# A linear-attention and mixture-of-experts kernel: a new order in its first two stages, and gate logits from x2 with centred weights

## The chip, the cores and the metric

The kernel runs on one core of a Trainium2 chip. The metric is the time of one execution on the device in microseconds (us); lower is better. TensorE multiplies matrices, VectorE and ScalarE work element by element, GpSimd sends the scattered rows here, and SyncE starts the plain DMA transfers. Each engine takes its instructions strictly in the order of the program and waits on semaphores for the others.

## The reference

Input x has 4096 rows (tokens) of 256. Two layers follow one another, each with a residual:

```python
x = x + attn(layernorm(x));  x = x + moe(layernorm(x))
# attn: q, k, v = x @ W + b;  Q = elu(q) + 1;  K = elu(k) + 1      (8 heads of 32)
#       KV = sum over tokens of K^T v;   out = Q KV / (Q . sum(K) + eps)
# moe:  logits = xf @ gate_w.T  (8 experts);  p = softmax(logits)
#       top 2 experts, their p divided by their sum;
#       out = sum over the two of p * (w2 relu(w1 x + b1) + b2)    (hidden 1024)
```

The sum KV runs over all tokens, so no output row of the attention can be made before the last token's K and v.

## The kernel before

Tokens go in NG = 8 groups of 512 (GT = 4 tiles of 128 rows). There are three stages.

**Stage 1** (slots over the groups). VectorE takes the statistics of group g, refines 1/sqrt(variance) in 12 small steps (`root`) and normalises (`normalise`, L744) into z. TensorE transposes z (`turn`, L1143), ScalarE copies the result out of PSUM into zT (`zt_copy`, L517). For the group before, b = g - 1, TensorE makes K tile by tile (`proj`, L1159 and L1163), the two Q chunks (`q_chunk`, L1179) and the products of phi(K) with z (`add_kv`, L1171), four of them, summed over all groups in PSUM. ScalarE makes the exponentials of K (`k_tile`, L524) and the two passes of a Q chunk (L531, L534); VectorE combines them (`k_fin`, L769; `q_fin`, L750). Beside this the 16 expert weights ("pieces" of 128 x 2048, in BATCHES of 1 or 2 to a group) are made into two fp16 parts: ScalarE squares a piece (`w_square`, L510), TensorE sums the squares over the partitions (`batch_sum`, L1133), VectorE makes a scale in five steps (`w_scale`), ScalarE rounds the high part (`round_piece`, L498, L501), VectorE makes the low part (`low_half`, L711, L714). The sums stand in PSUM bank 0, beside the transposes.

**The boundary.** When the last phi(K) product is done, m_in is copied out, turned by TensorE (`turn_sums`, L1203, L1205), multiplied with the K and V weights (L1220, L1223), and copied into a block-diagonal matrix kv_bd (L568, L851). `slot(i, u)` functions are put in order by `written_out`: each step has a lag in slots.

**Stage 2.** For group g TensorE makes numerators and denominators from Q and kv_bd (`numerators`, L1243). VectorE (`slot2`) divides, adds x into x2 (L904), takes the statistics and `root` steps of g, interleaved with the gate of group g - 1: top 2 of the logits (19 steps of a chain, GS), the softmax weights, the ranks and so the row numbers idx (L965). ScalarE normalises x2 into rows (`normalise2`, L582), TensorE transposes these rows (`turn2`), ScalarE copies (`z2t_copy`, L590), TensorE makes the logits (`logits`, L1260) and later the ranks (`rank`, L1268, L1270). `gap` (L594) is ScalarE's exponential of the difference of the two top logits. GpSimd sends each group's rows to the experts' places by 8 indirect DMAs (`scatter`, L460). After the last group VectorE makes the tables of tiles (`tables`) and the low parts of the last three pieces.

**Stage 3.** 32 pair tiles and 8 single tiles of rows each pass through their expert: `layer1` (L1305), `layer2` (L1321, L1323). Each engine first loads 8 expert numbers from the table into registers. The first rows are split by ScalarE (L628) and VectorE (L1090), then TensorE transposes them (L1335).

## Time and profile before

| | us |
|---|---|
| median of 3 runs (686.19 to 688.08) | 687.65 |
| the profiled execution | 686.52 |
| its span | 684.8 |
| busy: TensorE, VectorE, ScalarE, GpSimd | 591.9, 482.6, 321.0, 184.2 |
| busy share: TensorE, VectorE, ScalarE, GpSimd | 86%, 70%, 47%, 27% |

The page of the profile gives busy times of the engines, a chain of work followed back from the last instruction, and the costliest groups of instructions. The share of an engine over the whole span is a mean over stages which have different limits, so this document cuts the span by stage and reads the timelines of single engines there. A timeline row has the start, the duration from the first start to the last end, the engine and line, the operation, and, in brackets, how long the engine had been idle before and what released it. The granted clock is TensorE's, 1.00 for 2.4 GHz and 0.50 for 1.2 GHz.

### The profile page before, as it was taken

The numbers are of one execution on the slowest core, as the hardware profiler recorded it, in microseconds if no ns is written. First come the engines' busy times: TensorE is split into PE (matmuls) and PEld (weight loads), VectorE is DVE, ScalarE is ACT, GpSimd is POOL, SyncE is SP. The second block draws the span as 40 slices with busy tenths as digits, with TensorE's granted clock in tenths as the row PEclk, the third lists the DMA queues.
The fourth block names the chain that finished last, engine by engine and source line by source line (L and its number), as shares of the span: only waits on it lengthen the run. The fifth ranks groups of instructions, "written<-read, shape, count | busy, mean of one in ns | idle before, by whom it ended". The sixth has DMA issues, their size and how long they took to land.

```text
span 684.8 us, 15183 instructions
## 1 busy us (share of the span) xinstructions
PE 591.9 (86%) x4251; PEld 449.7 (66%) x4252; DVE 482.6 (70%) x1292; ACT 321.0 (47%) x569; POOL 184.2 (27%) x154
## 2 busy tenths in 40 slices
PE   6898978648788416899999999999999999998993
PEld 6665656438576404677777777777777777776771
DVE  6786875388999682576777767677776767776662
ACT  3777786524413132444544444454444445444541
POOL 1000000002777770032231323223132332313212
PEclk9999999755666556999999999999999999999997
DMA  8855614144765334132233322232332322223100
GB/s 303 352 211 224 261 49 149 59 150 134 277 225 196 135 142 151 34 49 50 46 56 56 48 48 43 49 47 54 56 47 48 47 47 37 37 38 48 24 3 1
DMA packets 30151, 68.97 MB, mean 101 GB/s; under 512 B 5409, under 2 KB 16545, under 8 KB 27937
## 3 DMA queue, kind: packets, MB, share of 16 engines
q1 hardware_dynamic: 16672, 51.18, 21.5%
q0 software_dynamic: 13440, 17.32, 14.2%
q8 instruction: 19, 0.31, 0.2%
q14 instruction: 20, 0.16, 0.1%
HBM read 41.40 MB, written 28.13 MB: 102 GB/s over the span
## 4 chain that ended last, share of the span: by engine, by line
PE 57%; DVE 3%; DMA 2%; POOL 2%; issue 2%; ACT 1%; DVEq 0%; SPq 0%; ACTq 0%; POOLq 0%
PE ps L1305 28%; PE ps L1321 17%; PE ps L1323 9%; PE ps L1335 2%; POOL rows_by_expert L460 1%; DMA out<-y,meta 1%; DMA rows_by_expert<-rows,idx 1%; PE ps L1260 1%; ACT zin L618 0%; DVE yv L1053 0%; DVE yu L1050 0%; DMA rin<-rows_by_expert 0%; ACT y L649 0%; PE ps L1143 0%; POOL out L478 0%
## 5 line engine op out<-in xcount | busy, mean ns | idle before, releaser
L1305 PE MATMUL ps<-zin,w_split 128*128 128x256 f16 (+1 forms) x1920 | 204.7, 265 | 4.2 <-ACT zin L618 4.1
L478 POOL DMA_INDIRECT out<-y,meta x72 | 111.8, 1553 | 310.8 <-ACT y L649 297.8
L1305 PEld LDWEIGHTS ps<-zin,w_split 128*128 x1920 | 176.4, 98 | 28.5 <-issue 6.1
L1321 PE MATMUL ps<-w_split,hhi 128*128 x576 | 173.5, 379 | 1.8 <-DVE yv L1053 1.3
L610 ACT ACTIVATE hhi<-hx 128x512 f16<-128x512 f32 (+1 forms) x160 | 93.3, 587 | 124.7 <-DVE hx L1065 124.1
L1065 DVE SCALAR_TENSOR_TENSOR hx<-ps,l_scale,b_scaled 128x512 f32<-128x512 f32 (+1 forms) x160 | 107.6, 692 | 17.1 <-issue 8.8
L460 POOL DMA_INDIRECT rows_by_expert<-rows,idx x64 | 70.1, 1095 | 183.2 <-DVE idx L965 164.3
L1323 PE MATMUL ps<-w_split,hlo 128*128 x576 | 115.2, 273 | 0.0
L1072 DVE SCALAR_TENSOR_TENSOR hlo<-hx,hhi 128x512 f16<-128x512 f32 (+1 forms) x160 | 101.3, 633 | 7.0 <-ACT hhi L610 1.0
L1323 PEld LDWEIGHTS ps<-w_split,hlo 128*128 128x128 f16 x576 | 56.3, 98 | 61.1
L649 ACT ACTIVATE y<-yv,meta 128x256 f32<-128x256 f32 x72 | 36.5, 508 | 97.6 <-DVE yv L1053 93.1
L1050 DVE SCALAR_TENSOR_TENSOR yu<-ps,y_scale,b_sb 128x256 f32<-128x256 f32 x72 | 34.6, 480 | 51.4 <-PE ps L1323 51.4
L1321 PEld LDWEIGHTS ps<-w_split,hhi 128*128 128x128 f16 x576 | 54.9, 98 | 14.1 <-issue 2.3
L1090 DVE TENSOR_TENSOR zsplit<-rin,zsplit 128x512 f16<-128x512 f32 (+1 forms) x40 | 25.6, 639 | 54.8 <-ACT zsplit L628 54.8
L1171 PE MATMUL ps<-z,kf 128*128 128x257 f32 x128 | 35.8, 404 | 6.3 <-DVE kf L769 6.3
L618 ACT ACTIVATE zin<-ps 128x1024 f16<-128x1024 f16 (+1 forms) x40 | 36.8, 921 | 2.0 <-PE ps L1335 2.0
L1053 DVE SCALAR_TENSOR_TENSOR yv<-ps,y_scale,yu 128x256 f32<-128x256 f32 x72 | 34.9, 484 | 2.6
L1243 PE MATMUL ps<-kv_blockdiag,qt_ring 128*128 128x132 f32 x128 | 29.7, 423 | 5.9 <-DVE x L886 5.6
L1163 PE MATMUL ps<-wkv_sb,zT 128*128 128x256 f32 x128 | 34.2, 395 | 0.0
L1260 PE MATMUL ps<-gw_sb,zT 128*128 128x8 f32 x128 | 25.4, 336 | 8.9 <-ACT zT L590 8.9
L1260 PEld LDWEIGHTS ps<-gw_sb,zT 128*128 128x128 f32 x128 | 24.7, 296 | 11.5 <-ACT zT L590 11.5
L1243 PEld LDWEIGHTS ps<-kv_blockdiag,qt_ring 128*128 128x128 f32 x128 | 27.8, 325 | 6.3 <-issue 5.9
(178 smaller groups left out, 620.3 us busy)
## 6 DMA issues: line engine op xcount, KB each, us to landing
w_split<-w SPq DMA_DIRECT2D x14, 1024.0 KB, 7.8
rin<-rows_by_expert SPq DMA_DIRECT2D x32, 272.0 KB, 2.7
x_ring<-x SPq DMA_DIRECT2D x16, 512.0 KB, 4.0
q_transposed<-qt_ring SPq DMA_DIRECT2D x8, 512.0 KB, 2.8
qt_ring<-q_transposed SPq DMA_DIRECT2D x8, 512.0 KB, 5.9
out<-x SPq DMA_DIRECT2D x8, 512.0 KB, 7.3
w_stage<-w SPq DMA_DIRECT2D x2, 1024.0 KB, 6.9
out<-y,meta POOLq DMA_INDIRECT x72, 3.8
```

The lines of the kernel that those rows point to most:

```text
L460: g.indirect_dma_start(out=scratch, out_offset=bass.IndirectOffsetOnAxis(ap=idx[:, r, k, j:j + 1], axis=0), in_=rows[:, r, j], in_offset=N ...
L478: g.indirect_dma_start(out=out, out_offset=bass.IndirectOffsetOnAxis(ap=meta[:, u, h, E:E + 1], axis=0), in_=y[:, u % 2, h], in_offset=Non ...
L610: a.activation(hhi[:, u % 2, 2 * k:2 * k + 2, 0:W], hx[:, k, :, 0:W], ACT.Relu).then_inc(hi_done, 1)
L618: a.activation(zin[:, u % 2, :, 0:W], ps[:, 6 + u % 2].bitcast(F16).rearrange("p (c n) -> p c n", n=TS)[:, :, 0:W], ACT.Copy).then_inc(zin ...
L649: a.activation(y[:, u % 2, h], yv[:, h], ACT.Copy, scale=meta[:, u, h].bitcast(F32)[:, dyn(e)]).then_inc(y_done, 1)
L1065: v.scalar_tensor_tensor(hx[:, k, :, 0:W], ps[:, k].rearrange("p (h n) -> p h n", h=2)[:, :, 0:W], l1_scale[:, dyn(e)], b1s[:, dyn(e), 2 * ...
L1072: v.scalar_tensor_tensor(hlo[:, u % 2, 2 * k:2 * k + 2, 0:W], hx[:, k, :, 0:W], 0.0, hhi[:, u % 2, 2 * k:2 * k + 2, 0:W], ALU.max, ALU.sub ...
L1243: ins = t.matmul(ps[:, 4 + j, f * NHC:(f + 1) * NHC], qt[:, u, f, j * P:(j + 1) * P], kv_bd[:, f], start=True, stop=True)
L1260: ins = t.matmul(ps[:, 2, j * E:(j + 1) * E], zT[:, u, c, j * P:(j + 1) * P], gw_sb[:, c], start=(c == 0), stop=(c == CC - 1))
L1305: ins = t.matmul(ps[:, k, h * TS:h * TS + W], w, zin[:, u % 2, zz, 0:W], start=(n == 0), stop=(n == 3 * CC - 1))
L1321: t.matmul(ps[:, 4 + h], hhi[:, u % 2, c, h * P:(h + 1) * P], both, start=(c == 0), stop=False)
L1323: ins = t.matmul(ps[:, 4 + h, C:2 * C], hlo[:, u % 2, c, h * P:(h + 1) * P], high, start=False, stop=(c == HC - 1))
```

## The change

Stage 1. TensorE makes both Q chunks and the transposes ahead of all four phi(K) products of a slot. ScalarE's slot is rewritten: the exponentials of tiles 0 and 1, one square, Q chunk 0, the exponentials of tiles 2 and 3, all high passes, the zT copy, the second square if there is one, Q chunk 1. VectorE normalises all four tiles in one go, then phi(K) of tiles 2 and 3, both Q chunks and the low halves.

Boundary. The batch sum, b1's sum and two new products (column sums of the gate weights) stand ahead of turn_sums; a square is done earlier, a high pass later. VectorE subtracts the column mean from the gate weights (gw_c).

Stage 2. TensorE transposes x2 itself rather than the normalised rows, and the logits use gw_c. They are thus not yet divided by the standard deviation; the choice of the top 2 doesn't change by that, and the difference of the two is multiplied by rstd in one new step (GS is 20). rstd and shift have two buffers. Scatters wait for the normalised rows too. The last batch's sum and scale move into the last slots, in another PSUM bank. The last three low halves wait until GpSimd has sent everything (all_sent).

```diff
                 pool.wait_ge(row_data, 2 * (n + 1))
+                pool.wait_ge(z2_done, GT * (n + 1))
...
             written_out(NG, [(scatter, 1)])
+            pool.sem_inc(all_sent, 1)
...
+            def slot(g):
+
+                b = g - 1
+                i, u = b // 2, b % 2
+                ahead = BATCHES[g]
+                if b >= 0:
+                    k_tile(i, u, 0)
+                    k_tile(i, u, 1)
+                w_square(ahead[0])
+                if b >= 0:
+                    q_chunk(i, u, 0)
+                    k_tile(i, u, 2)
+                    k_tile(i, u, 3)
+                if b >= 0:
+                    for n in BATCHES[b] if g < NG else BATCHES[b][:1]:
                         round_piece(n)
+                if g < NG:
+                    zt_copy(g // 2, g % 2)
+                for n in ahead[1:]:
                     w_square(n)
+                if b >= 0:
+                    q_chunk(i, u, 1)
...
 -            written_out(NG, [(normalise2, 1), (z2t_copy, 1),
-                             (lambda i, u: w_square(BATCHES[NG + 1][2 * i + u]) if 2 * i + u < len(BATCHES[NG + 1]) else None, 1),
-                             (gap, 1)])
+            written_out(NG, [(z2t_copy, 1), (gap, 2), (normalise2, 1),
+                             (lambda i, u: w_square(BATCHES[NG + 1][2 * i + u]) if 2 * i + u < len(BATCHES[NG + 1]) else None, 1)])
...
                 k_fin(2)
-                if norm:
-                    normalise(z[:, u], xr[:, u], 2, z1)
-                    normalise(z[:, u], xr[:, u], 3, z1)
                 k_fin(3)
-                if kv_on and norm:
-                    low_half(BATCHES[b][0])
+                if g >= 2:
+                    q_fin(g - 2, u, 1)
+                if kv_on:
                     q_fin(b, ub, 0)
-                    for n in BATCHES[b][1:]:
+                    for n in BATCHES[b] if norm else BATCHES[b][:1]:
                         low_half(n)
...
+            v.scalar_tensor_tensor(gw_c[:], gsum.unsqueeze(1).broadcast_to([P, CC, E]), -1.0 / C, gw_sb[:],
+                                   ALU.mult, ALU.add).then_inc(b1_read, 1)
...
-                    if not early(g, 1):
-                        dve.wait_ge(z2_done, GT * g)
+                    if not early(g, 2):
+                        dve.wait_ge(z2_done, GT * (g - 1))
...
                 c(v.tensor_tensor, wts[:, 0], mx[:, 1], mx[:, 0], ALU.subtract)
+                if attend and g == NG - 1:
+                    w_scale(w, NG + 1, 0)
+                c(v.tensor_tensor, wts[:, 0], wts[:, 0], rstd[:, ub], ALU.mult)
+                for k in range(1, 5):
+                    if attend and g == NG - 1:
+                        w_scale(w, NG + 1, k)
...
             v.memset(htmp[:], 0.0).then_inc(tables, 1)
+
+            dve.wait_ge(all_sent, 1)
             for n in BATCHES[NG + 1]:
                 low_half(n)
...
                     batch_sum(g)
-                    add_kv(0)
                     proj(2)
-                    add_kv(1)
                     proj(3)
-                    add_kv(2)
+                    q_chunk(1)
                 else:
-                    add_kv(3)
-                    if g == NG - 1:
-                        turn_sums()
-                    q_chunk(1)
+                    for j in range(GT):
+                        add_kv(j)
...
             def turn2(i, u):
-                turn(rows[:, g % BACK].bitcast(F32), i, u, z2_done, z2t_sb, z2t_psum)
+                pe.wait_ge(x2_done, 2 * i + u + 1)
+                turn(x2[:, u], i, u, None, z2t_sb, z2t_psum)
...
-            written_out(NG, [(turn2, 2), (logits, 2),
-                            (last_sum, 2), (numerators, 0), (rank, 2)])
+            written_out(NG, [(last_sum, 1), (numerators, 0), (turn2, 1), (rank, 2), (logits, 1)])
```

TensorE in a slot of stage 1 (the second group's), before. The K tiles read kbias, then wkv_sb and zT; the Q chunk is the product of zT and wq_sb; z and kf are the phi(K) products; ident and z are the transposes.

```order
L1179 MATMUL ps<-zT,wq_sb 128x512 x2
L1133 MATMUL ps<-am,ones 128x2
L1171 MATMUL ps<-z,kf 128x257 x2
L1159 MATMUL ps<-kbias,ones_b 128x256
L1163 MATMUL ps<-wkv_sb,zT 128x256 x2
L1171 MATMUL ps<-z,kf 128x257 x2
L1159 MATMUL ps<-kbias,ones_b 128x256
L1163 MATMUL ps<-wkv_sb,zT 128x256 x2
L1171 MATMUL ps<-z,kf 128x257 x2
L1143 MATMUL ps<-ident,z 128x128 x8
L1171 MATMUL ps<-z,kf 128x257 x2
L1179 MATMUL ps<-zT,wq_sb 128x512 x2
```

The same place in the changed kernel:

```order
L1192 MATMUL ps<-zT,wq_sb 128x512 x2
L1145 MATMUL ps<-am,ones 128x2
L1172 MATMUL ps<-kbias,ones_b 128x256
L1176 MATMUL ps<-wkv_sb,zT 128x256 x2
L1172 MATMUL ps<-kbias,ones_b 128x256
L1176 MATMUL ps<-wkv_sb,zT 128x256 x2
L1192 MATMUL ps<-zT,wq_sb 128x512 x2
L1156 MATMUL ps<-ident,z 128x128 x8
L1184 MATMUL ps<-z,kf 128x257 x8
```

The four phi(K) products, which stood between the K tiles and around the transposes, now stand last, behind the second Q chunk and the transposes.

ScalarE at the start of the program, before (dump is the square, kexp an exponential of K, qt_ring and qrelu the two Q passes, w_split from wsc a high pass):

```order
L517 ACTIVATE zT<-ps 128x1024
L510 ACTIVATE dump,am<-w_split 128x2048
L524 ACTIVATE kexp<-ps,neg 128x256 x2
L531 ACTIVATE qt_ring<-ps,bq_sb 128x512
L534 ACTIVATE qrelu<-ps,bq_sb 128x512
L524 ACTIVATE kexp<-ps,neg 128x256
L498 ACTIVATE w_split<-w_split,wsc 128x2048
L524 ACTIVATE kexp<-ps,neg 128x256
L517 ACTIVATE zT<-ps 128x1024
```

and in the changed kernel:

```order
L516 ACTIVATE dump,am<-w_split 128x2048
L523 ACTIVATE zT<-ps 128x1024
L530 ACTIVATE kexp<-ps,neg 128x256 x2
L516 ACTIVATE dump,am<-w_split 128x2048
L537 ACTIVATE qt_ring<-ps,bq_sb 128x512
L540 ACTIVATE qrelu<-ps,bq_sb 128x512
L530 ACTIVATE kexp<-ps,neg 128x256 x2
L504 ACTIVATE w_split<-w_split,wsc 128x2048
L523 ACTIVATE zT<-ps 128x1024
```

The first square moved ahead of the first zT copy; in the slot that follows a square moved from the end of the slot to behind the first two exponentials, and the high pass behind all four.

ScalarE in two slots of stage 2, before (wts is the exponential `gap`, rows the normalised rows) and in the changed kernel:

```order
L594 ACTIVATE wts<-wts 128x4
L582 ACTIVATE rows<-x,shift,rstd 128x256 x4
L590 ACTIVATE zT<-ps 128x1024
L594 ACTIVATE wts<-wts 128x4
L582 ACTIVATE rows<-x,shift,rstd 128x256 x4
```

```order
L598 ACTIVATE zT<-ps 128x1024
L602 ACTIVATE wts<-wts 128x4
L590 ACTIVATE rows<-x,shift,rstd 128x256 x4
L598 ACTIVATE zT<-ps 128x1024
L602 ACTIVATE wts<-wts 128x4
```

Before, a slot's zT copy (of the rows just normalised) stood ahead of the exponential of the same group. Now it is that of the next group which stands there, and the normalised rows come last.

## Rows read from the trace of the kernel before

**Rows 1.** The page's chain that ended last, by engine.
```profile
PE 57%; DVE 3%; DMA 2%; POOL 2%; issue 2%; ACT 1%; DVEq 0%; SPq 0%; ACTq 0%; POOLq 0%
```

**Rows 2.** Table by stretch: length, busy us (instructions) per engine, granted clock, DMA.
```profile
12.62:24.58 11.96, 11.96 (x56) 8.71 (x55) 9.48 (x36) 7.75 (x10) 0.00 (x0) 1.00 1.01 402
...
24.58:39.07 14.49, 12.37 (x57) 8.64 (x55) 10.05 (x36) 12.26 (x15) 0.00 (x0) 1.00 0.69 274
...
39.07:52.66 13.59, 12.13 (x57) 8.64 (x56) 12.24 (x38) 9.10 (x13) 0.00 (x0) 1.00 0.59 230
...
52.66:68.79 16.13, 14.01 (x57) 9.82 (x56) 10.19 (x36) 12.37 (x15) 0.00 (x0) 0.89 0.56 209
...
110.45:144.67 34.22, 21.84 (x87) 15.46 (x85) 13.62 (x30) 18.77 (x25) 0.00 (x0) 0.76 0.35 123
...
165.83:243.01 77.18, 53.07 (x277) 46.00 (x277) 66.11 (x346) 27.03 (x44) 58.82 (x56) 0.63 0.56 197
...
262.55:684.80 422.25, 404.11 (x3360) 304.98 (x3360) 287.48 (x504) 189.87 (x391) 111.80 (x72) 0.98 0.26 45
```

**Rows 3.** Timeline of TensorE, stage 1: start, us, what, [idle before and releaser].
```profile
44.43 1.14 PE L1171 MATMUL ps<-z,kf 128*128 128x257 f32 x4 [1.46 <-DVE kf L769]
...
58.06 0.38 PE L1133 MATMUL ps<-am,ones 128*128 128x2 f32 x2 [1.69 <-ACT dump L510]
```

**Rows 4.** Timelines of TensorE, ScalarE and VectorE, between the stages.
```profile
124.99 0.66 PE L1203 MATMUL ps<-ident,z 128*128 128x128 f32 x4 [0.52 <-DVE z L843]
...
126.10 1.98 PE L1179 MATMUL ps<-zT,wq_sb 128*128 128x512 f32 x4
...
130.24 0.83 ACT L568 ACTIVATE kv_blockdiag<-ps 32x33 f32<-32x33 f32 x4 [0.85 <-PE ps L1223]
...
135.09 0.56 PE L1133 MATMUL ps<-am,ones 128*128 128x1 f32 x2 [4.88 <-issue]
...
140.12 2.00 ACT L498 ACTIVATE w_split<-w_split,wsc 128x2048 f16<-128x2048 f32 x1 [5.14 <-DVE wsc L703]
...
142.16 2.35 DVE L711 SCALAR_TENSOR_TENSOR w_split<-w_split,wsc 128x2048 f16<-128x2048 f32 x1 [2.18 <-ACT w_split L498]
```

**Rows 5.** GpSimd's scatters: all 64 (ns min/median/max), and the last group's first.
```profile
L460 POOL DMA_INDIRECT rows_by_expert<-rows,idx x64: 963/969/2135, 165.8 to 254.5; - x64
...
243.01 0.96 POOL L460 DMA_INDIRECT rows_by_expert<-rows,idx  x1 [1.59 <-DVE idx L965]
```

**Rows 6.** Stage 2: VectorE's first wait, all idx steps, one idx step, TensorE's products.
```profile
160.09 0.17 DVE L917 COPY rows<-tok_ids 128x4 int32<-128x4 int32 x1 [1.61 <-PE ps L1260]
...
L965 DVE TENSOR_REDUCE idx<-pos x8: 219/220/222, 164.6 to 241.9; 128x8 int32<-128x64 f32 x8
...
230.16 0.22 DVE L965 TENSOR_REDUCE idx<-pos 128x8 int32<-128x64 f32 x1
...
199.25 3.58 PE L1260 MATMUL ps<-gw_sb,zT 128*128 128x8 f32 x16 [1.11 <-ACT zT L590]
...
202.69 3.65 PE L1243 MATMUL ps<-kv_blockdiag,qt_ring 128*128 128x132 f32 x15
```

**Rows 7.** Timeline of ScalarE at the start.
```profile
10.47 1.02 ACT L517 ACTIVATE zT<-ps 128x1024 f32<-128x1024 f32 x1 [7.19 <-PE ps L1143]
...
12.83 1.91 ACT L510 ACTIVATE dump<-w_split 128x2048 bf16<-128x2048 f32 x1 [1.33 <-DMA w_split<-w]
```

**Rows 8.** Timeline of VectorE, stage 1: phi(K) of tile 0, normalise of two tiles.
```profile
30.33 0.42 DVE L769 SCALAR_TENSOR_TENSOR kf<-kexp,ps 128x256 f32<-128x256 f32 x1 [3.38 <-ACT kexp L524]
...
33.41 0.74 DVE L744 TENSOR_SCALAR z<-x_ring,mean_var,rstd 128x256 f32<-128x256 f32 x2
```

**Rows 9.** Timelines of VectorE and TensorE before the expert stage.
```profile
248.70 0.07 DVE L1038 MEMSET htmp<- 128x16 f32 x1
...
254.98 1.46 PE L1120 MATMUL ps<-w_split,tri 128*128 128x512 f16 x3 [14.34 <-issue]
...
262.55 0.69 DVE L1090 TENSOR_TENSOR zsplit<-rin,zsplit 128x512 f16<-128x512 f32 x1 [6.96 <-ACT zsplit L628]
```

More of the change, by code:

```diff
@@ L564, in _ @@
             act.wait_ge(params_in, 16 * NPARAM)
-            written_out(NG, [(kq_side, 1), (zt_copy, 0), (rest, 1), (lambda i, u: squares(2 * i + u), 0)])
+            for g in range(NG + 1):
+                slot(g)
+            act.wait_ge(kv_sum, GT * NG)
+            a.activation(m_in[:, 0], ps[:, MBANK[0], 0:C + 1], ACT.Copy).then_inc(m_sb, 1)
+            act.wait_ge(mt_psum, 1)
+            a.activation(m_turned[:], ps[:, KBANK[0]].rearrange("p (c n) -> p c n", n=C), ACT.Copy).then_inc(mt_sb, 1)
             act.wait_ge(kv_all, 2)
@@ L571, in _ @@
                 round_piece(n)
-            squares(NG)
             for n in BATCHES[NG]:
@@ L582, in normalise2 @@
                     a.activation(rows[:, g % BACK, j, 0:C].bitcast(F32), x2[:, u, j], ACT.Identity,
-                                 bias=shift[:, j:j + 1], scale=rstd[:, j:j + 1]).then_inc(z2_done, 1)
+                                 bias=shift[:, u, j:j + 1], scale=rstd[:, u, j:j + 1]).then_inc(z2_done, 1)
             def z2t_copy(i, u):
@@ L843, in _ @@
             v.tensor_copy(m_in[:, 1], ps[:, MBANK[1], 0:C + 1]).then_inc(m_sb, 1)
-            low_half(BATCHES[NG - 1][0])
+            q_fin(NG - 1, (NG - 1) % 2, 1)
+            w, _ = chain(wscale_s, 4 * NG)
+            for k in range(3):
+                w_scale(w, NG, k)
             dve.wait_ge(mt_psum, 1)
             v.tensor_copy(ksum, ps[0:1, KBANK[1], 0:C]).then_inc(mt_sb, 1)
-            q_fin(NG - 1, (NG - 1) % 2, 0)
-            w, _ = chain(wscale_s, 4 * NG)
+            for k in range(3, 5):
+                w_scale(w, NG, k)
             dve.wait_ge(kv_all, 1)
@@ L971, in _ @@
             dve.wait_ge(q_done, CC * NG)
-            w, _ = chain(wscale_s, 4 * (NG + 1))
-            for k in range(5):
-                w_scale(w, NG + 1, k)
             dve.wait_ge(wscale, NB)
@@ L1214, in _ @@
             written_out(NG, [(lambda i, u: project(i, u, 0), 1), (turn1, 0), (lambda i, u: project(i, u, 1), 1)])
+            pe.wait_ge(h_steps, 1)
+            for c in range(CC):
+                t.matmul(gsum, ones32[:], gw_sb[:, c], start=(c == 0), stop=(c == CC - 1))
+            t.matmul(b1sum, ones32[:], b1max[:], start=True, stop=True).then_inc(b1_all, 1)
+            batch_sum(NG)
+            turn_sums()
             pe.wait_ge(mt_sb, 2)
```

115 lines of the change are left out of this document (46 added, 69 removed).

## The prediction

> **What bounds the kernel now.** I read first the chain that ended last [rows 1]: it is TensorE's by 57%, nearly all in the expert stage. The table by stretch [rows 2] then divides the 684.8 us. Its last row, 422.25 us, is the expert stage with TensorE busy for 404.11: the change leaves it alone, and I take it over unchanged. What can move is the 262.55 us ahead of it, in four parts.
>
> Stage 1, 12.62 to 110.45, is seven slots. The first has no wait and takes 11.96 us, all of it TensorE; the others take 13.59 or 14.49 (three more rows repeat these), and one takes 16.13 at a granted clock of 0.89. [Rows 3] show what TensorE waits for: 1.46 us for phi(K) in a slot with one square ahead of the exponentials, 1.69 for the second square in a slot with two, and then once more for phi(K). So the queue of ScalarE sets the slot: squares stand ahead of the exponentials that VectorE needs for phi(K), and phi(K)'s products stand ahead of TensorE's other work.
>
> The boundary, 110.45 to 144.67, is 34.22 us with TensorE busy for 21.84 at 0.76. [Rows 4] give its line of events.
>
> Stage 2 is not TensorE's: of the 77.18 us from the first scatter to the first of the last group, GpSimd is busy for 58.82 in 56 scatters and, with (77.18 - 58.82 - 1.59)/55 = 0.30 us between two of them, never idle but for 1.59 us before 243.01 [rows 2, 5]. VectorE is busy for 66.11. Its slots take (230.16 - 164.6)/6 = 10.93 us [rows 6], and GpSimd's eight scatters (243.01 - 1.59 - 165.83)/7 = 10.80. These two run side by side, and TensorE and ScalarE have room.
>
> The end, 243.01 to 262.55, is eight scatters, their landing, and the load of the first rows.
>
> **The start: +3.2 us.** ScalarE's new order puts the first square ahead of the copy of zT that the first K product needs. The square starts at 12.83, when its weight has landed, and holds the engine for 2.0 us; the copy of 1.02 us then ends at 15.85 [rows 7], where the product started at 12.62 [rows 2]. Nothing hides this. If the weight came first, the loss would be 0; if it came later, each us is lost.
>
> **Seven slots: -13.8 us.** Now TensorE does four K tiles, both Q chunks, the transposes of the next group and then all eight phi(K) products. The exponentials 0 and 1 stand first on ScalarE, so phi(K) has over 6 us before its products. No work is added, so the slot without waits is the first one's 11.96 us; I take 12.0, 84.0 in all against 97.83. What could be late next? VectorE: its busy time over a pair of slots is 10.05 + 12.24, or 11.1 a slot [rows 2]. With two low halves it ends some 1.4 us late, and the next slot, with one, makes that good. In such a slot phi(K) 0 comes at 3.2 us after the slot's start and K tile 2 needs it at 3.9; normalise, which ends 4.4 us after phi(K) 0 (3.08 to its start, then four passes of 0.35 [rows 8]), ends at 7.6, just when the transposes want it. ScalarE has about 10.8 us of work (two to three passes of 1.9 to 2.1, one copy, four exponentials, four Q passes), and its zT copy, even behind two high passes, ends 0.5 us before the next K product. So three engines fit in 12.0, two of them with under 1 us to spare. The ends are 11.96, which gives -14.1, and 13.0 if half of the old waits stay ((13.59 + 14.49)/2 - 11.96 = 2.1 a slot), which gives -6.8.
>
> The slow stretch in the old slot of 16.13 costs 1.64 against its like of 14.49 [rows 2]. The same waits stood in two other slots, at a clock of 1.00, so a row cannot tell whether it comes back; I leave it out of the new sum, and it is +1.6 at the upper end. The Trainium skill (TensorE: Matmul & The Clock Gate, What's actually happening) has it that the array runs throttled unless activity releases it: by that rule a stage 1 without waits has no slow stretch, the sum is as I made it, and one like the old trace's would make it 1.6 worse.
>
> **The boundary: -10.3 us.** The last group's Q chunk moves ahead of its products, a square and TensorE's sums move off the path, and one of two rounded pieces stays behind. Counted from the last group's first K product: products end at 11.1 (the 12.0 of a slot less the transposes). The two new matmuls for the gate column sums, b1's and the batch sum stand before turn_sums; these are four fp32 matmuls of width 8 or 1, and one took 0.56 us at a low clock [rows 4], with its successor beginning 0.4 us after it: 0.9 us, bounds 0.5 and 1.7. From turn_sums to the last copy of the block diagonal took 124.99 to 131.07 = 6.1, with a Q product of 1.98 in it that is gone [rows 4]: 4.2 to 6.1, I take 4.9, since turn and copies must still hand over: 16.9. Numerators follow and hide. ScalarE then makes two high passes of 1.9 to 2.0, ending at 20.8, VectorE the last low half of 2.35 [rows 4] and two memsets: 23.4, and 0.5 for handovers, 23.9 against 34.22. Where did the 10 us go? Old, the batch sum waited for a square at 135.09 and everything behind it, scale, high pass at 140.12 and low half at 142.16, came after [rows 4]. The centred weights cost VectorE 0.2 while it waits for ScalarE: nothing. The new end of this part is VectorE's, not the numerators', which have 3 us of cover.
>
> **Stage 2 to the last group: +0.1 us.** To the first scatter: old 21.16. VectorE waited 1.61 us for the first logits [rows 6]; now the transposes read x2 and not the normalised rows, so these logits are some 4 us earlier. But the softmax's exponential now stands behind the next group's zT copy on ScalarE, and that waits on TensorE through numerators (3.87), logits (3.58) and transposes. At those low-clock durations [rows 6] the exponential comes 1.3 us after VectorE wants it, so nearly all of the 1.61 is given back; at the full clock none is. I take 20.7, bounds 19.8 and 21.2. Then the period: VectorE gains one product of gap by rstd, 0.2 us, for 10.93 + 0.2 = 11.13, above GpSimd's 10.80, so VectorE is the bound: 6 x 11.13, the five scale steps of the last batch now inside the last slot 0.8, and eight scatters 10.2 = 77.8 against 77.18. The bound below is GpSimd alone, 75.6 + 0.3. Above: the loop rank, logits, numerators, transposes, copy, exponential is 11.4 us at low-clock durations, and msum to the next slot's end another 11.1, two periods in all, so 11.24 a slot and +0.7. Together -0.5 + 0.6.
>
> **The end: +1.2 us.** VectorE now holds the three last low halves until the last scatter is sent. Gain: the last scatters took up to 2.135 us against a median of 0.969 while these passes ran [rows 5]; eight undisturbed ones take 9.9 us. Loss: the passes, 3 x 2.3, then run after it, to 16.8. Both VectorE and ScalarE then still load eight registers from the table. TensorE's eight took from the end of the tables, 248.77, to 254.98 [rows 9], 6.2 us. ScalarE's last high pass waits for the first low half, and VectorE's loads can start when that pass is done, at 14.4: 20.6, against 19.54 for the first low rows [rows 9]. I take 20.7. If loads cost VectorE nothing the landing of the rows decides, about 18.3; if they start only behind the last pass it is 23.0. So -1.3 to +3.5.
>
> **Sum.** +3.2 - 13.8 - 10.3 + 0.1 + 1.2 = -19.6 us. The profiled execution took 686.52 us around its span of 684.8, and so 666.9; the median of the runs shown, 687.65, lies 1.13 above it, so I name 668.0.
>
> **Rivals.** (a) *Stage 1 keeps half of its waits.* VectorE's margin at K tile 2 and at the transposes is under 1 us, and I have counted no handover twice. At 13.0 a slot: +7.0, 675. For it: VectorE's 12.24 in a two-piece slot. Against it: the pair's mean of 11.1. Chance 0.17. (b) *Stage 2 is paced by the loop through ScalarE's queue*, exponential behind copy: with TensorE at the low clock throughout and a handover in each of six steps a slot takes 11.9, +5 in all, 673. Chance 0.13. (c) *Better than the sum*: stage 2 at GpSimd's own pace, the exponential never late, register loads hidden: -1.9 - 0.9 - 2.0, 663. Chance 0.10. (d) *Slower than before*: the same loop as (b). VectorE would wait in each slot for the exponential, and the 19.6 us are gone if a slot takes 11.13 + 19.6/7 = 13.9 us, which needs TensorE's part of two periods 5.6 us longer than the low-clock rows give. The copy could only be that late if numerators had to wait for their q or x loads. 689 or more; chance 0.02. (e) *The clock*: a low stretch as in the slot of 16.13 in several slots, say five of them, +8: 676. Chance 0.05. The forecast, 664.5 to 671, has 0.53.
>
> The range of 8 in 10 takes in the forecast, (c) from 662.5 and (a) and (b) up to 675.5. A run-to-run difference of under 0.3% (2.1 us) cannot be told from no change; nearly all cases lie far beyond it: faster 0.96, within 0.3% 0.02, slower 0.02.
>
> **What would show it.** In the new profile: first K product near 15.9; slots of 12.0 without TensorE waits; the first denominators of stage 2 near 124; first scatter near 144, idx steps of 11.1 apart; last eight scatters of 0.97 each, starting near 222; VectorE's first zsplit near 243; the rest 422 us. It is wrong if slots alternate (VectorE), if ScalarE's exponential in stage 2 ends after msum, or if the expert stage moves at all.

## The result and the profile after

| | before | after |
|---|---|---|
| median, us (lowest to highest) | 687.87 (686.19 to 689.58) | 665.21 (664.54 to 666.19) |
| profiled execution, its span | 686.52, 684.8 | 666.19, 664.4 |

The ratio is 0.967, with a 95% interval of 0.9653 to 0.9687. The time lies 2.8 us below the forecast of 668.0 and inside the range.

I cut the span of after at the events that cut it before, and set the two beside each other:

| stretch | before | after | moved | predicted |
|---|---|---|---|---|
| start to first K product | 12.62 | 15.87 | +3.25 | +3.2 |
| seven slots of stage 1 | 97.83 | 84.82 | -13.0 | -13.8 |
| boundary, to the first denominators | 34.22 | 23.38 | -10.8 | -10.3 |
| to the first scatter | 21.16 | 19.67 | -1.5 | -0.5 |
| first to last group's first scatter | 77.18 | 77.16 | 0.0 | +0.6 |
| to VectorE's first zsplit | 19.54 | 19.66 | +0.1 | +1.2 |
| expert stage | 422.25 | 423.84 | +1.6 | 0 |
| sum | 684.8 | 664.4 | -20.4 | -19.6 |

The table by stretch of after has the same columns as [rows 2]: length, then busy us and instructions of TensorE, its weight loads, VectorE, ScalarE and GpSimd, then the granted clock.

```profile
15.87:29.77 13.90, 13.90 (x54) 10.21 (x55) 9.21 (x34) 10.10 (x13) 0.00 (x0) 0.85 0.92 359
29.77:41.59 11.82, 11.82 (x56) 8.73 (x55) 10.00 (x34) 10.93 (x15) 0.00 (x0) 1.00 0.51 186
...
100.69:124.07 23.38, 17.04 (x91) 12.85 (x89) 13.81 (x30) 14.12 (x21) 0.00 (x0) 0.96 0.52 180
...
143.74:220.90 77.16, 48.02 (x261) 45.81 (x261) 69.50 (x369) 25.88 (x43) 59.16 (x56) 0.61 0.58 199
...
240.56:664.40 423.84, 405.41 (x3360) 305.20 (x3360) 287.41 (x504) 189.91 (x391) 111.80 (x72) 0.98 0.27 46
```

From the second slot on TensorE is busy for the whole slot at the full clock, 11.82 us where [rows 2] had 13.59 to 16.13; the other five such slots are as long. The first slot is as full, but took 13.90 at a clock of 0.85. The expert stage has the instructions it had and is 1.6 us longer.

The timelines of ScalarE and then of TensorE at the start, which answer to [rows 7]:

```profile
12.91 1.91 ACT L516 ACTIVATE dump<-w_split 128x2048 bf16<-128x2048 f32 x1 [9.62 <-DMA w_split<-w]
...
14.81 1.00 ACT L523 ACTIVATE zT<-ps 128x1024 f32<-128x1024 f32 x1
```

```profile
15.87 2.07 PE L1176 MATMUL ps<-wkv_sb,zT 128*128 128x256 f32 x4 [3.09 <-ACT zT L523]
...
17.95 1.91 PE L1176 MATMUL ps<-wkv_sb,zT 128*128 128x256 f32 x4
```

The copy now waits for a square that itself waits for its weight. That costs 3.25 us, as predicted. What the prediction did not see is behind it: a row of four K products takes 2.07 us and the next 1.91, where such a row takes 1.03 at the full clock.

At the end of the boundary VectorE's timeline, against [rows 4]:

```profile
119.30 2.35 DVE L721 SCALAR_TENSOR_TENSOR w_split<-w_split,wsc 128x2048 f16<-128x2048 f32 x1 [2.82 <-ACT w_split L507]
121.57 2.35 DVE L718 SCALAR_TENSOR_TENSOR w_split<-w_split,wsc 128x2048 f16<-128x2048 f32 x1
...
124.07 0.19 DVE L900 TENSOR_SCALAR den<-ps 128x32 f32<-128x32 f32 x1
```

Its two low halves follow ScalarE's high pass by a wait, and then the denominators come at once: the path ends on VectorE, as forecast.

Between there and the first scatter, ScalarE's and GpSimd's timelines:

```profile
139.00 1.02 ACT L598 ACTIVATE zT<-ps 128x1024 f32<-128x1024 f32 x1 [3.10 <-PE ps L1156]
140.49 0.21 ACT L602 ACTIVATE wts<-wts 128x4 f32<-128x4 f32 x1 [0.46 <-DVE wts L679]
```

```profile
143.74 1.15 POOL L465 DMA_INDIRECT rows_by_expert<-rows,idx  x1 [140.63 <-DVE idx L978]
...
210.73 0.96 POOL L465 DMA_INDIRECT rows_by_expert<-rows,idx  x1 [1.09 <-DVE idx L978]
```

The copy is done before VectorE's wts, and the exponential is not late: ScalarE waited 0.46 us for VectorE, not the other way round. Between 143.74 and 210.73 no scatter waits for anything but the 0.30 us of issue (0.45 once).

VectorE and GpSimd at the end of stage 2, against [rows 9] and [rows 5]:

```profile
223.15 0.07 DVE L1048 MEMSET htmp<- 128x16 f32 x1
223.23 2.35 DVE L721 SCALAR_TENSOR_TENSOR w_split<-w_split,wsc 128x2048 f16<-128x2048 f32 x1
...
240.56 0.69 DVE L1102 TENSOR_TENSOR zsplit<-rin,zsplit 128x512 f16<-128x512 f32 x1 [10.45 <-ACT zsplit L635]
```

```profile
223.70 2.72 POOL L465 DMA_INDIRECT rows_by_expert<-rows,idx  x1 [0.30 <-issue]
226.73 1.95 POOL L465 DMA_INDIRECT rows_by_expert<-rows,idx  x1 [0.31 <-issue]
228.98 1.96 POOL L465 DMA_INDIRECT rows_by_expert<-rows,idx  x1 [0.30 <-issue]
...
233.80 0.97 POOL L465 DMA_INDIRECT rows_by_expert<-rows,idx  x1 [0.30 <-issue]
```

The wait for all_sent held nothing back. The first low half began 0.08 us after the memset, 10.6 us before the last scatter, and three scatters beside the three passes took twice their time, as before the change.

Last, TensorE into the expert stage, after and then before:

```profile
229.31 4.02 PE L1132 MATMUL ps<-w_split,tri 128*128 128x512 f16 x9 [14.09 <-issue]
241.30 1.03 PE L1347 MATMUL ps<-ident,zsplit 128*128 128x128 f16 x8 [7.98 <-DVE zsplit L1102]
243.65 7.82 PE L1317 MATMUL ps<-zin,w_split 128*128 128x256 f16 x48 [1.31 <-ACT zin L625]
...
254.08 7.08 PE L1317 MATMUL ps<-zin,w_split 128*128 128x256 f16 x48 [2.17 <-ACT zin L625]
```

```profile
263.30 1.04 PE L1335 MATMUL ps<-ident,zsplit 128*128 128x128 f16 x8 [4.78 <-DVE zsplit L1090]
265.64 8.28 PE L1305 MATMUL ps<-zin,w_split 128*128 128x256 f16 x48 [1.31 <-ACT zin L618]
...
276.54 5.41 PE L1305 MATMUL ps<-zin,w_split 128*128 128x256 f16 x48 [2.17 <-ACT zin L618]
```

The first tile was slow before the change too, 8.28 us for 7.82 now; the second took 5.41 and takes 7.08. From the first tile's start to the third's it is 22.99 us for 21.79: 1.2 of the 1.6 us. The other 0.4 lies behind the third tile's start, 0.3 of it behind the last tile's (20.69 us to the end for 20.39).

### The profile page after: what moved, and what is told of

Its sections match the earlier page's. It is cut to its first block, busy times and chain, and to the rows that moved or that the text cites. A ratio compares the mean times of both kernels' runs of the same rounds, so it can differ in the third digit from the quotient of the medians.

```text
span 664.4 us, 15210 instructions
## 1 busy us (share of the span) xinstructions
PE 580.9 (87%) x4255; PEld 447.8 (67%) x4256; DVE 482.8 (73%) x1301; ACT 320.4 (48%) x569; POOL 185.0 (28%) x154
## 4 chain that ended last, share of the span: by engine, by line
PE 58%; POOL 3%; DVE 3%; DMA 2%; issue 2%; ACT 1%; SPq 0%; DVEq 0%; POOLq 0%; ACTq 0%
PE ps L1317 28%; PE ps L1333 18%; PE ps L1335 9%; POOL rows_by_expert L465 3%; PE ps L1347 2%; DMA out<-y,meta 1%; ACT zin L625 0%; DVE yv L1065 0%; DVE yu L1062 0%; DMA rin<-rows_by_expert 0%; DMA rows_by_expert<-rows,idx 0%; DVE hx L1077 0%; ACT y L656 0%; POOL out L484 0%; DVE zsplit L1102 0%
## 5 line engine op out<-in xcount | busy, mean ns | idle before, releaser
L1077 DVE SCALAR_TENSOR_TENSOR hx<-ps,l_scale,b_scaled 128x512 f32<-128x512 f32 (+1 forms) x160 | 107.6, 692 | 19.5 <-PE ps L1317 10.6
L516 ACT ACTIVATE dump<-w_split 128x2048 bf16<-128x2048 f32 x14 | 26.6, 1901 | 9.6 <-DMA w_split<-w 9.6
L1347 PE MATMUL ps<-ident,zsplit 128*128 128x128 f16 x288 | 23.1, 222 | 9.3 <-DVE zsplit L1102 9.3
L598 ACT ACTIVATE zT<-ps 128x1024 f32<-128x1024 f32 x8 | 8.2, 1023 | 47.4 <-PE ps L1156 47.4
```

The source lines that it names most:

```text
L1077: v.scalar_tensor_tensor(hx[:, k, :, 0:W], ps[:, k].rearrange("p (h n) -> p h n", h=2)[:, :, 0:W], l1_scale[:, dyn(e)], b1s[:, dyn(e), 2 * ...
L1347: ins = t.transpose(ps[:, 6 + u % 2].bitcast(F16)[:, c * TS + h * P:c * TS + (h + 1) * P], zsplit[:, u % 2, h, c * P:(c + 1) * P], ident16[:])
```

## The experiments

All are edits of the changed kernel unless said otherwise. The kernel before ran beside each, on three chips: 687.96 for e1 to e4, 687.54 for e5 to e8, 686.47 for e9 to e11. Beside after's own runs it was 687.87, so experiments are best set against after by their ratios.

**e1: stage 1 alone.** The changed order of stage 1, boundary and start stays; the gate from x2, the scatters' and low halves' waits, the gap multiply and the last batch's steps go back. Core of the edit:

```diff
-                pool.wait_ge(z2_done, GT * (n + 1))
-            dve.wait_ge(all_sent, 1)
-                c(v.tensor_tensor, wts[:, 0], wts[:, 0], rstd[:, ub], ALU.mult)
-            written_out(NG, [(last_sum, 1), (numerators, 0), (turn2, 1), (rank, 2), (logits, 1)])
+            written_out(NG, [(turn2, 2), (logits, 2),
+                            (last_sum, 2), (numerators, 0), (rank, 2)])
```

> The changed kernel with everything of stage 2 and the end put back as before: logits from the normalised rows, raw gate weights, old order of ScalarE and TensorE there, low halves without the wait. Theory (the ledger of the two traces): the gate part is worth only the 1.5 us between the first denominators and the first scatter, since GpSimd's scatters and VectorE's slot of 10.93 pace the rest: 665.2 + 1.5 = 666.7 us, with 21.1 us from denominators to first scatter and 77.2 to the last group's. Rival: the gate part takes waits out of every slot of stage 2, at least 0.5 us each: 669 or more, and 80 us or more between these scatters.

Measured: 666.79 (666.21 to 666.82), ratio 0.9694 (0.9678 to 0.971), span 665.1. The old wait for the first logits is back, on VectorE's timeline:

```profile
140.10 0.17 DVE L923 COPY rows<-tok_ids 128x4 int32<-128x4 int32 x1 [1.61 <-PE ps L1267]
```

From the first denominators (124.69) it takes 21.15 us to the first scatter, 76.94 to the last group's, 19.11 to zsplit and 423.2 to the end: 540.4, where after has 19.67 + 77.16 + 19.66 + 423.84 = 540.3. So the gate part gains 1.5 us at the first scatter and hands it back in three later places. Nearly the whole gain is the order of stage 1 and of the boundary. The medians differ by 1.6 us, of which the spans show 0.7, and that 0.7 lies ahead of the first K product (16.59 against 15.87); the rest is between executions, and the two intervals overlap. So the 666.7 that I had expected was met by the later first product and the spread between executions, not by the gate part.

**e2: TensorE's old order in stage 1**, all else new.

```diff
                     batch_sum(g)
+                    add_kv(0)
                     proj(2)
+                    add_kv(1)
                     proj(3)
-                    q_chunk(1)
+                    add_kv(2)
                 else:
-                    for j in range(GT):
-                        add_kv(j)
+                    add_kv(3)
+                    q_chunk(1)
```

> The changed kernel with TensorE's order in stage 1 as before (phi(K) products between the K tiles and around the transposes, second Q chunk last); ScalarE's and VectorE's order stay new. Theory: the waits left because ScalarE's queue was put in another order; TensorE's own order is a smaller part. phi(K) 2 now comes after all four normalise passes, at 7.0 us in a slot and 8.3 in one that VectorE begins late, and TensorE would want it at 7.5: about 0.8 us in every second slot, and 1.7 us for the Q chunk in the boundary: 665.2 + 3 + 1.7 = 670 us. Rival: phi(K) products last is what removes the waits: slots of 13 us or more again, 674 us or more.

Measured: 673.2 (673.12 to 674.47), ratio 0.9796 (0.9777 to 0.9814), span 671.5. My 670 was too low. Stage 1's slots are 14.64 and then 12.88 and 12.75 in turn, and the boundary is 25.0. TensorE's timeline shows two waits:

```profile
42.32 1.13 PE L1176 MATMUL ps<-wkv_sb,zT 128*128 128x256 f32 x4 [0.82 <-ACT zT L523]
...
50.53 1.13 PE L1184 MATMUL ps<-z,kf 128*128 128x257 f32 x4 [0.27 <-DVE kf L776]
```

So phi(K) last in the slot is worth about 1 us a slot and 1.6 at the boundary, 8 of the 24 us. The rest is, by difference, ScalarE's and VectorE's new orders and the work moved at the boundary; no run has these apart. The wait for phi(K) that I had expected is 0.27 us; the larger one, 0.82, is for ScalarE's copy, which stands behind the later transposes. The waits do not make up the whole us of a slot: the busy time is longer too, 12.06 and 12.43 us for 11.82.

**e3: the first copy ahead of the first square.**

```diff
+                if g == 0:
+                    zt_copy(0, 0)
                 w_square(ahead[0])
...
-                if g < NG:
+                if 0 < g < NG:
                     zt_copy(g // 2, g % 2)
```

> The changed kernel with the first zT copy ahead of the first square on ScalarE, as it was before the change; nothing else. Theory: the first K product starts at 12.6 instead of 15.87 us, 3.2 us, and TensorE is idle for 2.2 instead of 5.3 us before it, so that the low clock of the first slot (13.80 us against 11.82 for the others) does not come: 1.9 us more. 665.2 - 5.1 = 660.1 us. Rival: the clock has nothing to do with that idle time, and only 3.2 us come back: 662.0. Second rival: the squares are late then and their lateness is handed on: 664 or more.

Measured: 661.12 (659.8 to 661.42), ratio 0.9608 (0.959 to 0.9626), span 659.7. The first K product is at 12.80, so 3.1 of the 3.25 us come back. But the first slot was to fall to 11.9 and did not, as the table by stretch shows:

```profile
12.80:26.31 13.51, 13.51 (x56) 9.63 (x56) 10.72 (x39) 11.28 (x16) 0.00 (x0) 0.87 1.01 412
26.31:38.13 11.82, 11.82 (x57) 8.73 (x56) 10.00 (x34) 10.93 (x15) 0.00 (x0) 1.00 0.63 237
```

TensorE had still been idle for 2.24 us ahead of it. Whether idle time causes the low clock stayed open and went to e5 and e9.

**e4: a hold that holds.** GpSimd signals all_sent with an instruction of its engine, instead of with a bare step of the semaphore.

```diff
-            pool.sem_inc(all_sent, 1)
+            g.memset(sent_flag[:], 0.0).then_inc(all_sent, 1)
```

> The changed kernel, in which GpSimd reports that all is sent by a memset of its own behind the last scatter, not by a bare semaphore step: the three last low halves then truly wait. In the changed kernel they began at 223.23 us, 0.08 us after the tables and with six of the last eight scatters still to come. Theory as in the prediction: eight scatters of 0.97 us, low halves after them, and VectorE's eight register loads behind these: the first low rows 20.7 us after the last group's first scatter instead of 19.65, so 665.2 + 1.0 = 666.2 us. Rival: register loads cost VectorE little, the rows' landing decides, and the shorter scatters are a gain: about 662.5 us.

Measured: 664.74 (663.39 to 666.0), ratio 0.9666 (0.9643 to 0.9688), span 663.1. VectorE:

```profile
230.23 2.35 DVE L722 SCALAR_TENSOR_TENSOR w_split<-w_split,wsc 128x2048 f16<-128x2048 f32 x1 [7.98 <-POOL sent_flag L471]
...
234.76 2.35 DVE L722 SCALAR_TENSOR_TENSOR w_split<-w_stage,wsc,w_split 128x2048 f16<-128x2048 f32 x1
240.24 0.69 DVE L1103 TENSOR_TENSOR zsplit<-rin,zsplit 128x512 f16<-128x512 f32 x1 [3.14 <-issue]
```

Now the passes wait 7.98 us, and of the last eight scatters the first takes 1.23 us and the others 0.97. The last group's first scatter is at 219.93, so zsplit comes after 20.31 us, where after has 19.66: both effects of the prediction exist, shorter scatters and later passes, and they cancel within 0.7 us. The time cannot be told from that of after.

**e5 and e9: TensorE kept busy at the start.** Ninety products into an unused bank fill its idle time. In e5 they stood in a function that runs twice, so they also ran inside the first slot; e9 has them once.

```diff
                 if early(g, 1):
+                    if part == 0:
+                        keep_warm(tri[:], 7, 90)
                     pe.wait_ge(params_in, 16 * NPARAM)
```

> Ninety products of 128 columns into an unused bank are put on TensorE between its last transposes and its first K product, where the changed kernel leaves it idle from about 10 to 15.9 us. Theory A: the granted clock of 0.50 to 0.85 at 16 to 22 us comes from that idle time, so with the filler the first slot takes 11.9 us as the other six do, not 13.9, and the time is 665.2 - 2 = 663.3. Rival B: the first slot's low clock has another cause (before the change an idle of 2.2 us did not lower it, and with the first copy moved ahead an idle of 2.3 us did): the slot still takes 13.5 or more and the time is 665 to 666. The day the first weight lands moves both by up to 1 us, so the slot's length decides, not the time.

> The filler of 90 products stands once, ahead of the first K product (in the run before, it also stood in the middle of the first slot, where it took 5.0 us at 23.6 us). Theory (the low clock of the first slot comes from TensorE's idle time before it): the granted clock is 1.00 from 9 to 27 us, the first slot takes 11.9 us instead of 13.9, and the time is 665.2 - 2.0 = 663.2, within 1 for the day the first weight lands. Rival (the filler only lengthens what stands before, or the slot is held by something else): slot 13.5 or more, time 665 or above.

Measured: e5 668.09 (667.52 to 669.02), ratio 0.972 (0.9697 to 0.9743), span 665.8; e9 664.12 (662.33 to 664.55), ratio 0.9663 (0.9642 to 0.9685), span 662.2. The tables by stretch, e5 and then e9:

```profile
15.35:32.25 16.90, 16.90 (x147) 13.80 (x145) 9.53 (x35) 10.71 (x14) 0.00 (x0) 1.00 0.89 360
```

```profile
10.00:16.02 6.02, 5.41 (x94) 5.17 (x93) 3.97 (x15) 2.91 (x3) 0.00 (x0) 1.00 1.01 393
16.02:27.94 11.92, 11.92 (x55) 8.84 (x55) 9.26 (x34) 10.03 (x14) 0.00 (x0) 1.00 1.01 404
```

In e5 the second set ran from 23.59 to 28.61, and 16.90 - 5.02 = 11.88; the second set is what puts its time above after's. In e9 the slot is 11.92, at a clock of 1.00. With TensorE kept busy ahead of it the low clock is gone, so it came from the idle time there, and it costs 2.0 us. The ratio of e9 does not show it beside that of after, as their intervals overlap; the slot and the span do.

**e6 and e10: the same at the end.** e6 has 40 warm-up products instead of 9 ahead of the expert stage. e10 has 46, and six in the first tile's wait for zin:

```diff
-            keep_warm(w1s[:, 0, 0, 0:4].rearrange("p m n -> p (m n)"), 7, 9)
+            keep_warm(w1s[:, 0, 0, 0:4].rearrange("p m n -> p (m n)"), 7, 46)
...
                 if early(j, 1):
                     pe.wait_ge(wlo, 2 * NG)
+                    keep_warm(w1s[:, 0, 0, 0:4].rearrange("p m n -> p (m n)"), 7, 6)
```

> The warm-up products ahead of the expert stage are 40 instead of 9, which fills the 8 us in which TensorE is idle before the first token tile. Theory A: the 1.6 us that the expert stage lost comes from the low clock in its first two tiles (0.63 and 0.84 of full speed in two stretches of 11 us, against 0.59 and 1.00 before the change); with the filler the first two tiles run at full clock, take about 5.4 us each for 7.8 and 7.1, and since 7 us of TensorE is saved the time falls by 2 to 4 us, to 661 to 663. Rival B: the first tiles wait on something else (the first gathered rows, VectorE's steps), the tiles are shorter only in the records and the time stays at 665. Rival C: the filler runs over the moment at which the first tile is ready (at the low clock 40 products take up to 17 us), and the time rises by up to 4 us.

> 46 warm-up products instead of 9 ahead of the expert stage, and 6 more between the first transposes and the first tile, where TensorE waited 1.31 us for ScalarE's copy. Theory A (any idle stretch of about 2 us here is followed by a low clock, so filling both gives the first tile its full clock): the first tile takes 5.4 to 6 us instead of 7.8 to 8.3, the second 5.4, and the time is 665.2 - 3.5 = 661.7, within 1. Rival B (the first tile is slow for another reason, such as its first weights): the first tile stays near 8, and the time is 664 to 665, as with 40 products.

Measured: e6 664.71 (664.53 to 665.29), ratio 0.9665 (0.9644 to 0.9687), span 663.4; e10 663.39 (662.67 to 664.2), ratio 0.966 (0.9642 to 0.9678), span 661.5. TensorE's timeline of e6, then of e10:

```profile
229.73 10.29 PE L1132 MATMUL ps<-w_split,tri 128*128 128x512 f16 x40 [14.09 <-issue]
241.86 0.62 PE L1347 MATMUL ps<-ident,zsplit 128*128 128x128 f16 x8 [1.84 <-DVE zsplit L1102]
243.79 8.34 PE L1317 MATMUL ps<-zin,w_split 128*128 128x256 f16 x48 [1.31 <-ACT zin L625]
...
254.74 5.41 PE L1317 MATMUL ps<-zin,w_split 128*128 128x256 f16 x48 [2.17 <-ACT zin L625]
```

```profile
230.51 11.69 PE L1132 MATMUL ps<-w_split,tri 128*128 128x512 f16 x46 [14.08 <-issue]
242.68 0.62 PE L1348 MATMUL ps<-ident,zsplit 128*128 128x128 f16 x8 [0.47 <-DVE zsplit L1102]
243.34 1.47 PE L1132 MATMUL ps<-w_split,tri 128*128 128x512 f16 x6
244.64 5.40 PE L1318 MATMUL ps<-zin,w_split 128*128 128x256 f16 x48
...
252.66 5.41 PE L1318 MATMUL ps<-zin,w_split 128*128 128x256 f16 x48 [2.17 <-ACT zin L625]
```

In e6 the first tile is slow and the second fast, as in the kernel before, after idle times of 1.84 and 1.31 us. With these filled too, e10's first two tiles take 5.40 and 5.41. Counted from the last group's first scatter to the end, after takes 664.4 - 220.90 = 443.5 us, e6 663.4 - 221.34 = 442.1, e10 661.5 - 222.15 = 439.35. From the first tile's start to the third's e10 takes 18.91 us, after 22.99 and the kernel before 21.79: the low clock cost 4.1 us in after and 2.9 before. That after's longer idle time made the difference of the two is not shown, and other runs speak against it. e3, whose end is after's to the letter:

```profile
237.72 1.03 PE L1349 MATMUL ps<-ident,zsplit 128*128 128x128 f16 x8 [8.31 <-DVE zsplit L1104]
240.22 8.17 PE L1319 MATMUL ps<-zin,w_split 128*128 128x256 f16 x48 [1.47 <-ACT zin L627]
...
251.00 5.41 PE L1319 MATMUL ps<-zin,w_split 128*128 128x256 f16 x48 [2.17 <-ACT zin L627]
```

It has the longer idle time and takes 21.67 us to the third tile, e5 21.81 with 8.29 us of idle; e1, with the old end and 4.04 us of idle, takes 22.53. So how much of the two tiles runs slowly differs from run to run, and after's 1.2 us lie within that. The 0.4 us behind the third tile stay in e10. In e6 and e10 the first slot took 14.64 and 14.95 us, longer than after's 13.90, which hides part of the gain in the time.

**e7: ScalarE's exponential ahead of its copy in stage 2.**

```diff
-            written_out(NG, [(z2t_copy, 1), (gap, 2), (normalise2, 1),
+            written_out(NG, [(gap, 2), (z2t_copy, 1), (normalise2, 1),
```

> In stage 2 ScalarE takes the exp of a group's gap ahead of the copy of the next group's turned rows, as a test of the rival in which stage 2 is paced by a loop through ScalarE's queue. Theory: the slot of stage 2 is set by GpSimd and VectorE, which are both near 11 us a slot, so the distance from the first to the last group's first scatter stays at 77.2 within 0.4 and the time at 665.2 within 1. Rival (the loop): the slot follows the order on ScalarE; with exp ahead, the copy is late by what exp waits, logits with it, and the distance moves by 0.5 us a slot or more in either direction, 3.5 us over seven slots.

Measured: 665.77 (664.76 to 665.86), ratio 0.9682 (0.966 to 0.9704). First to last group's first scatter: 142.48 to 219.62, 77.14 us, against 77.16. The loop through ScalarE's queue does not pace stage 2, and rivals (b) and (d) fall.

**e8: the residual add cut to 8 of 256 columns**, to see what paces stage 2. The other 248 columns of x2 lack their residual, so its output is another one.

```diff
-                    v.tensor_tensor(x2[:, u], x2[:, u], xr[:, u], ALU.add).then_inc(x2_done, 1)
+                    v.tensor_tensor(x2[:, u, :, 0:8], x2[:, u, :, 0:8], xr[:, u, :, 0:8], ALU.add).then_inc(x2_done, 1)
```

> The residual add that makes x2 works on 8 columns of each 256 (the rest of x2 lacks its residual, so the output is another one): VectorE's step of about 1.2 us a group becomes some 0.1. Theory A (GpSimd is the bound of stage 2, VectorE just beside it): the distance from the first to the last group's first scatter falls only to GpSimd's own work, about 10.8 a slot, 75.6 to 76.5. Rival B (VectorE alone is the bound, and GpSimd's scatters and multiply get shorter with it): about 10 a slot, 70 to 71.5. Rival C (a loop through the engines sets it): 77.2 as it is. Each us of the distance should be seen in the time.

Measured: 657.25 (656.27 to 657.59), ratio 0.9554 (0.9531 to 0.9577), span 655.7. First to last group's first scatter is 141.99 to 213.60, 71.61 us, just above rival B's 71.5 and far below theory A's 75.6. The span is 8.7 us shorter than after's; besides these 5.6 us, 1.9 lie between the first slot and the first scatter, where two adds stand, and 1.4 behind the last group's. GpSimd's timeline, first of after and then of e8, each at the second and third scatter:

```profile
145.19 1.67 POOL L465 DMA_INDIRECT rows_by_expert<-rows,idx  x1 [0.31 <-issue]
147.17 0.97 POOL L465 DMA_INDIRECT rows_by_expert<-rows,idx  x1 [0.30 <-issue]
```

```profile
143.44 0.99 POOL L465 DMA_INDIRECT rows_by_expert<-rows,idx  x1 [0.30 <-issue]
144.74 0.97 POOL L465 DMA_INDIRECT rows_by_expert<-rows,idx  x1 [0.30 <-issue]
```

In after one scatter of each eight falls beside the add (VectorE, 144.77 to 146.00) and takes 0.70 us more. Without the add none does, and GpSimd runs end to end at 71.61/7 = 10.23 us a slot, eight times 1.27 and little else. So GpSimd's 10.80 of the prediction was not its own time: 0.7 of it is VectorE's add. VectorE, rid of 1.04 us of its 10.96, would step at 9.92; its idx steps come 10.16 apart over the first four, close to GpSimd's pace. What holds it there no row shows. The Trainium skill (GPSIMD Engine Reference, Specifications) says that GpSimd's SBUF interfaces are shared with VectorE and contend with VectorE instructions that read two operands from SBUF, as this add does; e8 agrees: with 1.04 us of the add gone, the scatter beside it is 0.7 us shorter and the slot 0.8. What a scatter costs VectorE, no run here shows.

**e11: what helped, together**: the copy first (e3), 40 filler products at the start, the filled end (e10).

> All that the runs before point to, together: ScalarE copies the first group's turned rows before its first square (that gave 4.1), 40 filler products ahead of the first K product (for the 1.7 to 2.0 that a slow first slot costs) and the filled end (1 to 3.5). If they add up: 665.2 - 4.1 - 1.7 - 2 = 657.4, between 656 and 659. If the gains at the end are eaten by the wait for the first rows, or the start by VectorE's z: 659.5 to 661.

Measured: 656.87 (656.59 to 658.63), ratio 0.9572 (0.9551 to 0.9592), span 655.0. It beats both kernels: 29.6 us less than before's median on the same chip, and 8.3 less than after's, with ratios whose intervals lie apart. The table by stretch:

```profile
12.61:24.55 11.94, 11.94 (x56) 8.80 (x55) 9.03 (x35) 10.43 (x13) 0.00 (x0) 1.00 1.01 400
24.55:36.37 11.82, 11.82 (x56) 8.73 (x55) 11.34 (x38) 11.82 (x17) 0.00 (x0) 1.00 0.77 301
```

Against the profile of after: start -3.26, first slot -1.96, from zsplit to the end 655.0 - 235.53 = 419.47, so -4.37, and all between within 0.2: -9.4 us in the span.

## Why the prediction was right, and where not

**The size of it.** From its own sum (666.9) the profiled execution (666.19) is 0.7 us away. The forecast added 1.13 for the median's distance from the profiled execution of before; in after the median lay 0.98 below the profiled one. So 2.1 of the 2.8 us are this offset, which carried over nothing that the change has.

**The start** was right, +3.25 for +3.2, as far as the weight lands where it did. Over the runs the first square, which begins when its weight has landed, began between 10.99 and 13.62 us. In the seven other runs which have the square first and no filler at the start, the first product came 2.96 or 2.97 us behind it, as in after.

**The seven slots** had the right mechanism, which e2 supports: no waits, TensorE full. The six later ones took 11.82, not 12.0, and gained 1.1 more than predicted. The first cost 1.9 more, for its low clock. The prediction treated a slow stretch as something that comes by chance, with 1.6 us at the upper end; e5, e9 and e11, with the idle time filled, show it as a result of that idle time, which the new start lengthened: 2.14 us ahead of the first K tile before, and now 2.25, one product of 0.27 us and 3.09 more. The rule which the prediction cited from the Trainium skill (TensorE: Matmul & The Clock Gate, What's actually happening), that the array is throttled unless activity releases it, agrees with the six slots at 1.00 and with the filler's effect on the first; I had applied it to the slots and not to what stands ahead of the first one. Rivals (a) and (e) did not come.

**The boundary** was 0.5 us better than predicted. From turn_sums (112.34) to the last copy of the block diagonal (117.24) took 4.9 us as taken. turn_sums itself began 11.65 us after the K product, for 12.0, and from that last copy to the denominators it took 6.83 us, for 7.0.

**To the first scatter** the step that failed is "the exponential comes 1.3 us after VectorE wants it". It was priced with TensorE's old low-clock rows in a line: logits 3.58, numerators 3.87, transposes. Those logits took 2.36 us here (131.18), at a mean clock of 0.79; the numerators took 3.87 and the transposes 1.91. The copy was over at 140.02, and the exponential began at 140.49, after 0.46 us of waiting for wts. So the 1.61 us of [rows 6] were kept nearly whole (-1.5), below my lower bound of 19.8.

**The period** was 0.6 us better. VectorE's idx steps are 10.96 us apart over the first four slots, for 11.13 predicted and 10.93 before; the fifth took 11.32 and the sixth, with the scale steps inside, 12.00. The prediction had VectorE as the bound, above GpSimd's 10.80. Over these four slots neither of the two shows a wait, GpSimd only its 0.30 us of issue, so the rows name no single bound, and e8 shows that the two are not independent. Of the new multiply's 0.2 us little is seen. Before, idx began 0.25 to 0.33 us after the step that it follows, now 0.25 or 0.26; what gave back the rest I have not traced.

**The end** failed in its premise: "VectorE now holds the three last low halves until the last scatter is sent". The trace has no such hold. The signal is a bare semaphore step on GpSimd, and it was given while scatters were still to come. That each engine takes its instructions strictly in order, as said at the start, does not hold for this signal: it came ahead of scatters that stand before it. Without a hold the end is the old one, +0.1 us. e4, where the hold is real, gives 20.31 us, near the 20.7, but that is luck: the prediction let VectorE's register loads start at 14.4 us, ahead of its own last pass, and take 6.2. In e4 the last pass ends 17.2 us after the last group's first scatter, and zsplit comes 3.14 behind it. So the loads stand behind the last pass, which I had priced at 23.0, and take no more than half of the time I gave them.

**The expert stage** was carried over "unchanged" and moved by +1.6 us, which the prediction itself had named as a sign of an error. Its work is the same. 1.2 us came between the first and the third tile, at the low clock that idle time ahead of the stage brings, as e10 shows by taking it away. But that clock cost 2.9 us before the change too, and the 1.2 more are not shown to come from the change: the idle time grew from 4.78 to 7.98 us, and e3 and e5 took 21.67 and 21.81 us there with 8.3, less than the kernel before. The 0.4 us behind the third tile stay open; e1, without the new gate, has 0.1 of them.

The misses by step are +0.8, -0.5, -1.0, -0.6, -1.1 and +1.6; they sum to -0.8, so a good part of the forecast's closeness is cancellation.

**Still open**: before the change TensorE was idle for 2.14 us ahead of the first K product and the first slot ran at 1.00; in e3 it was idle for 2.24 us there and the clock fell. What tells these two apart was not tried. In e3 TensorE had also been idle for 0.48 us ahead of the transposes, before the change not at all. Nor does the length of the idle time give the cost: in the nine runs of the changed kernel without filler at the start, after among them, the first slot took 13.40 to 14.95 us, 14.64 with 1.97 us of idle right ahead of it (e2) and 13.81 with 3.73 (e1). And the kernel before has one profile; its executions had spans of 684.4 to 687.6 us, so whether its first slot always runs at 1.00 is not known.

## What to carry to other kernels

Put what the others need ahead of what only fills an engine, and let the consumer with the longest queue take the late product last: here that alone was worth 1 us in each slot. A stage which "doesn't change" still depends on what TensorE does just before it: give a wait ahead of TensorE a second price, the clock after it, and fill the idle time with products if they cost nothing. Compare such a stretch over several runs before you put its length down to the change: here the same code differed by 1.3 us. And look in the trace whether a hold holds.

## What I had not expected of the hardware

- The clock's cost after idle stretches of 2 to 8 us, and that it can be bought off: first slot 13.90 to 11.92 us (e9), first two tiles 7.82 and 7.08 to 5.40 and 5.41 us (e10). An idle stretch of 1.31 us, just behind one of 1.84, still left a tile at 8.34 us (e6). The cost did not follow the length of the idle time (e1, e2, e3).
- A bare semaphore step on GpSimd ran at least 10.6 us ahead of the scatters that stand before it in the program; a memset as the carrier waited for them (e4: 230.08, when the last scatter, started at 229.11, was done).
- A scatter beside VectorE's add took 1.67 instead of 0.97 us, and beside a low half 1.95 to 2.72.
- The first weight, whose load the runs issue alike, landed up to 2.6 us apart from run to run (10.99 us in e5, 13.62 in e1).
